# A long convolution whose images overlap, channel by channel, and its group norms computed one layer earlier

## What was changed

Four things change.

- In `norm_gelu_add`, which ends each image of the deformable layer, VectorE takes statistics of the finished pieces (16 `bn_stats` an image) and keeps mean and variance of each partition in `kept`.
- `image_norms` no longer reads the images: it works on `kept` alone, and puts four rows for each image (mean, reciprocal deviation, and the factor and term of the added input) in DRAM.
- `toep` is loaded by ScalarE's queue in eight transfers, beside the first transform of image 0.
- The first transform of image b+1 is done inside the last phase of image b: piece q of its spectrum overwrites piece q of image b's, once that is turned. Four `tiles` become two `tiles` for the next image and two `outs`, in which input, scaled input and sum of a piece of image b stand one after the other.

The core of the diff:

```diff
+            def statistics(k):
+                for i in range(k, k + 2):
+                    dve.wait_ge(s["added"], i + 1)
+                    last = nc.vector.bn_stats(st["raw"][:, i, :], out(i).rearrange("p r w -> p (r w)"))
+                if k == 14:
+                    last.then_inc(s["chain"], 1)
...
                 if k >= 2:
                     sum_pieces(k - 2)
+                if k >= 4:
+                    statistics(k - 4)
             sum_pieces(14)
+            statistics(12)
+            statistics(14)
+            dve.wait_ge(s["chain"], 12)
+            link(dve, s["chain"], 13, nc.vector.bn_aggr(st["mv"][:], st["raw"][:].rearrange("p k s -> p (k s)")))
+            nc.vector.tensor_copy(t.kept[:, bass.ds(t.b, 1), :].rearrange("p b k -> p (b k)"), st["mv"][:])
...
+        def load_x(sp, b, q):
+            if q >= 2:
+                sp.wait_ge(s["rows_done"], 2 * (q - 1))
+            both(sp, tiles[:, q % 2], src[b][:, 4 * q:4 * q + 4, :], x_in[q % 2])
+
+        def normalise(dve, q):
+            dve.wait_ge(x_in[q % 2], 32 * (q // 2 + 1))
+            if q == 0:
+                dve.wait_ge(norms_in, 16)
+            nc.vector.tensor_tensor(tiles[:, q % 2], tiles[:, q % 2], row(0, q), ALU.subtract).then_inc(s["centred"], 1)
+            dve.wait_ge(s["centred"], q + 1)
+            nc.vector.tensor_tensor(tiles[:, q % 2], tiles[:, q % 2], row(1, q), ALU.mult).then_inc(s["scaled"], 1)
...
                     for q in range(NQ + 1):
                         if q < NQ:
                             if q >= 2:
-                                sp.wait_ge(s["out_set"], q - 1)
-                            both(tiles[:, q % 2], src[b][:, 4 * q:4 * q + 4, :], raw_in[q % 2])
+                                sp.wait_ge(stored[q % 2], 32 * (q // 2))
+                            both(sp, outs[:, q % 2], src[b][:, 4 * q:4 * q + 4, :], raw_in[q % 2])
+                            if nxt is not None:
+                                load_x(sp, nxt, q)
                         if q >= 1:
                             sp.wait_ge(s["out_set"], q)
-                            both(dst[b][:, 4 * q - 4:4 * q, :], tiles[:, 2 + (q - 1) % 2], stored[(q - 1) % 2])
+                            both(sp, dst[b][:, 4 * q - 4:4 * q, :], outs[:, (q - 1) % 2], stored[(q - 1) % 2])
...
+                        if nxt is not None and g in (4, 8):
+                            normalise(dve, g // 4 - 1)
...
                     for q in range(NQ):
                         dve.wait_ge(s["turn_done"], q + 1)
                         if q >= 1:
...
                         nc.vector.tensor_copy(turned[:, 1, :], p2[:, q % 2, 1, :]).then_inc(s["turn_copied"], 1)
                         if q >= 1:
                             output(q - 1)
+                        if nxt is not None and 2 <= q + 1 < NQ:
+                            normalise(dve, q + 1)
                     output(NQ - 1)
...
+                        if nxt is not None and q >= 1:
+                            copy_rows(act, q - 1)
...
                         last.then_inc(s["back_done"], 1)
+                        if nxt is not None:
+                            forward(pe, q)
```

More of the change, by code:

```diff
@@ L1251, with deformable_conv @@
 RING = 5
-def deformable_conv(nc, a, scratch):
+def deformable_conv(nc, a, scratch, kept):
     with ExitStack() as ctx:
@@ L1257, in deformable_conv @@
         t = Parts()
-        t.a, t.scratch = a, scratch
+        t.a, t.scratch, t.kept = a, scratch, kept
         t.images = [sb(f"df_x{i}", [P, 68, W + 4]) for i in range(2)]
@@ L1948, with long_conv @@
 PARTS = (6.28125, 0.00193023681640625, 5.066394805908203e-06, 3.968374517882012e-09)
-def long_conv(nc, a, scratch):
+def long_conv(nc, a, scratch, kept):
     kernel_table(nc, a, scratch)
[L1953 to L1969, removed]
+    norm_rows = nc.dram_tensor("norm_rows", (B, 4, C), F32, kind="Internal").ap()
+    image_norms(nc, a, kept, norm_rows)
+    convolve_images(nc, a, scratch, norm_rows)
 def reduce_angle(nc, step, x, t):
@@ L2159, in kernel_table, with image_norms, _ @@
         clear(nc, [loaded, chain, pe_s, act_s, stored])
-def image_norms(nc, a, scratch, norms, toep, toep_in):
+def image_norms(nc, a, kept, norm_rows):
     with ExitStack() as ctx:
         sb, ps, sem = allocators(nc, ctx)
[L2166 to L2177, removed]
-        with nc.Block() as block:
+        rows = sb("in_rows", [P, B, 4])
+        dev = sb("in_dev", [P, B, 4])
+        pair = sb("in_pair", [P, P])
+        bias = sb("in_bias", [C, 1])
+        ident = sb("in_ident", [C, C])
+        turned = sb("in_turned", [4 * B, C])
+        pm = ps("in_pm", [P, 512])
+        consts, chain, mean_done, var_done, root_done, turn_done, stored = (sem("in_" + n) for n in ("consts", "chain", "mean_done", "var_done", "root_done", "turn_done", "stored"))
+        with nc.Block() as block:
+            @block.sync
+            def _(sp):
+                sp.dma_start(pair[:], a["pair"]).then_inc(consts, 16)
+                sp.dma_start(bias[:], a["bias3"].rearrange("a c -> c a")).then_inc(consts, 16)
+                sp.dma_start(ident[:], a["ident"][0:C, 0:C]).then_inc(consts, 16)
+                sp.wait_ge(chain, 14)
+                sp.dma_start(norm_rows.rearrange("b k c -> (b k) c"), turned[:]).then_inc(stored, 16)
+                sp.wait_ge(stored, 16)
+            @block.tensor
+            def _(pe):
+                pe.wait_ge(consts, 48)
+                nc.tensor.matmul(pm[:, 0:B], pair[:], kept[:, :, 0], start=True, stop=True).then_inc(mean_done, 1)
+                pe.wait_ge(chain, 3)
+                nc.tensor.matmul(pm[:, B:2 * B], pair[:], dev[:, :, 1], start=True, stop=True).then_inc(var_done, 1)
+                pe.wait_ge(chain, 13)
+                nc.tensor.transpose(pm[0:4 * B, 64:64 + C], rows[0:C].rearrange("p b k -> p (b k)"), ident[:]).then_inc(turn_done, 1)
+            @block.scalar
+            def _(act):
+                act.wait_ge(chain, 4)
+                nc.scalar.activation(dev[:, :, 3], dev[:, :, 2], ACT.Sqrt).then_inc(root_done, 1)
@@ L2179, in _ @@
             @block.vector
             def _(dve):
[L2181 to L2240, removed]
@@ L2243, in convolve_images, with step @@
-def convolve_images(nc, a, scratch, norm_rows, toep, toep_in):
+                count = [0]
+                def step(ins):
+                    count[0] += 1
+                    link(dve, chain, count[0], ins)
+                dve.wait_ge(mean_done, 1)
+                step(nc.vector.tensor_copy(rows[:, :, 0], pm[:, 0:B]))
+                step(nc.vector.tensor_tensor(dev[:, :, 0], kept[:, :, 0], rows[:, :, 0], ALU.subtract))
+                nc.vector.tensor_tensor(dev[:, :, 0], dev[:, :, 0], dev[:, :, 0], ALU.mult).then_inc(var_done, 1)
@@ new lines, in _ @@
+                dve.wait_ge(var_done, 1)
+                step(nc.vector.tensor_tensor(dev[:, :, 1], dev[:, :, 0], kept[:, :, 1], ALU.add))
+                dve.wait_ge(var_done, 2)
+                step(nc.vector.tensor_scalar(dev[:, :, 2], pm[:, B:2 * B], EPS, None, ALU.add))
+                dve.wait_ge(root_done, 1)
+                step(nc.vector.reciprocal(dev[:, :, 0], dev[:, :, 3]))
+                step(nc.vector.tensor_tensor(dev[:, :, 1], dev[:, :, 0], dev[:, :, 0], ALU.mult))
+                step(nc.vector.tensor_tensor(dev[:, :, 1], dev[:, :, 1], dev[:, :, 2], ALU.mult))
@@ new lines, in _ @@
+                step(nc.vector.tensor_scalar(dev[:, :, 1], dev[:, :, 1], -0.5, 1.5, ALU.mult, ALU.add))
+                step(nc.vector.tensor_tensor(rows[:, :, 1], dev[:, :, 0], dev[:, :, 1], ALU.mult))
+                step(nc.vector.tensor_scalar(rows[0:C, :, 2], rows[0:C, :, 1], bias[:, 0:1], None, ALU.mult))
+                step(nc.vector.tensor_tensor(rows[0:C, :, 3], rows[0:C, :, 0], rows[0:C, :, 2], ALU.mult))
+                step(nc.vector.tensor_scalar(rows[0:C, :, 3], rows[0:C, :, 3], -1.0, None, ALU.mult))
@@ L2246, in convolve_images @@
+                step(nc.vector.tensor_scalar(rows[0:C, :, 2], rows[0:C, :, 2], 1.0, None, ALU.add))
+                dve.wait_ge(turn_done, 1)
+                step(nc.vector.tensor_copy(turned[:], pm[0:4 * B, 64:64 + C]))
+        clear(nc, [consts, chain, mean_done, var_done, root_done, turn_done, stored])
+def convolve_images(nc, a, scratch, norm_rows):
     NQ, NG, F4 = C // 4, H // 4, 4
@@ L2248, in convolve_images @@
         sb, ps, sem = allocators(nc, ctx)
+        toep = sb("lc_toep", [P, NF, W])
         spec = sb("ci_spec", [P, 2, H, C])
-        tiles = sb("ci_tiles", [P, 4, 4, W])
+        tiles = sb("ci_tiles", [P, 2, 4, W])
+        outs = sb("ci_outs", [P, 2, 4, W])
         turned = sb("ci_turned", [P, 2, 512])
@@ L2254, in convolve_images @@
         ident = sb("ci_ident", [P, P])
-        bias = sb("ci_bias", [P, C])
         nb = sb("ci_nb", [P, 4, C])
@@ L2258, in convolve_images @@
         p2 = ps("ci_p2", [P, 2, 2, 512])
```

(141 more changed lines are left out.)

## The computation

```python
def _gn(v, G=32, eps=1e-5):
    B_, C_, H_, W_ = v.shape
    g = v.reshape(B_, G, C_ // G, H_, W_)
    m = jnp.mean(g, axis=(2, 3, 4), keepdims=True)
    s = jnp.var(g, axis=(2, 3, 4), keepdims=True)
    return ((g - m) / jnp.sqrt(s + eps)).reshape(v.shape)
...
    # layer 3, input (B, C, H, W) is _gn(x); fh, fw = 2 * H, 2 * W
    k_f = jnp.fft.rfftn(k, s=(fh, fw), axes=(1, 2)) / (fh * fw)
    u_f = jnp.fft.rfftn(input, s=(fh, fw), axes=(2, 3))
    yc = jnp.fft.irfftn(u_f * k_f[:, None], s=(fh, fw), axes=(2, 3))[..., :H, :W]
    out = yc + input * bias[:, :, None, None]
```

## The kernel as it stood

| what | value |
|---|---|
| median of 3 runs | 11010.98 us (10997.25 to 11025.08) |
| the profiled execution's own time | 11003.56 us |
| its span | 11001.8 us |
| PE busy | 7760.9 us (71%) |
| DVE busy | 6566.7 us (60%) |
| POOL busy | 4749.3 us (43%) |
| ACT busy | 2175.5 us (20%) |
| DVE operation on a 128x512 piece of the convolution (four lines of code) | 684 to 691 ns |
| POOL operation on such a piece (two lines of code) | 1043 and 1044 ns |

### One profiled run, no edit

How to read it: one execution, slowest core, us unless ns; L and a number is a source line. 1 busy time by engine, 2 the same in 40 slices (tenths; PEclk the granted TensorE clock), 3 DMA queues, 4 the chain that set the end, 5 groups by cost and what they waited for, 6 DMA issues and landing times. The chain is left out here.

```text
span 11001.8 us, 103480 instructions
## 1 busy us (share of the span) xinstructions
PE 7760.9 (71%) x34531; PEld 4060.5 (37%) x34532; DVE 6566.7 (60%) x9187; ACT 2175.5 (20%) x3130; POOL 4749.3 (43%) x2911
## 2 busy tenths in 40 slices
PE   4777757878676577677956849395779793287877
PEld 3556535565322232222322212131223231166666
DVE  3666512212487788778857858385788795533333
ACT  1333323323200100001111101110110111123232
POOL 0000166767011111167866848386678793011212
PEclk8777767878888888888978979597889896599999
DMA  4333344443222222210001020200100103722222
GB/s 82 62 62 62 102 118 115 102 103 102 61 57 58 60 58 56 60 33 19 13 21 35 1 55 1 52 4 24 31 16 17 32 1 90 148 67 72 72 67 75
DMA packets 635367, 622.87 MB, mean 57 GB/s; under 512 B 129818, under 2 KB 516037, under 8 KB 629784
## 3 DMA queue, kind: packets, MB, share of 16 engines
q1 hardware_dynamic: 595532, 563.86, 22.9%
q0 software_dynamic: 37408, 43.07, 1.7%
q10 hardware_dynamic: 1928, 9.47, 0.3%
HBM read 455.06 MB, written 161.12 MB: 56 GB/s over the span
## 5 line engine op out<-in xcount | busy, mean ns | idle before, releaser
L1618 POOL TENSOR_TENSOR df_work<-df_work 128x1024 f32<-128x1024 f32 (+1 forms) x1280 | 3075.7, 2403 | 774.5 <-DVE df_work L1677 555.1
L1677 DVE TENSOR_TENSOR df_work<-df_pmix,df_x 128x1024 f32<-128x1024 f32 (+1 forms) x1664 | 1888.7, 1172 | 359.1 <-PE df_pmix L1543 354.7
L1543 PE MATMUL df_pmix<-df_work,df_mix 32*128 32x512 f32 x6400 | 1376.5, 680 | 282.8 <-DVE df_work L1645 201.4
L1517 PE MATMUL df_pa<-df_x,df_field_taps 128*114 128x512 f32 x2304 | 1177.0, 632 | 188.3 <-PEq L43 93.0
L1174 POOL TENSOR_TENSOR sm_prod<-sm_prod,sm_raws 128x512 f32<-128x512 f32 x128 | 222.6, 1739 | 1526.8 <-DVE sm_prod L1166 1526.8
L1543 PEld LDWEIGHTS df_pmix<-df_work,df_mix 32*128 32x128 f32 x6400 | 394.9, 192 | 1212.1 <-DVE df_work L1677 755.5
L2307 POOL TENSOR_TENSOR ci_tiles<-ci_tiles,ci_nb 128x512 f32<-128x512 f32 x128 | 133.5, 1043 | 1513.6 <-DMA ci_tiles<-map_x 1513.6
L1531 PE MATMUL df_pspread<-df_fields,df_spread 115*128 115x512 f32 x1536 | 771.6, 641 | 0.0
L1517 PEld LDWEIGHTS df_pa<-df_x,df_field_taps 128*114 128x114 f32 x2304 | 371.6, 181 | 938.0 <-issue 910.6
L1108 PE MATMUL sm_conv<-sm_x,sm_w 128*128 128x512 f32 x1280 | 600.4, 616 | 135.4 <-DVE sm_prod L1166 109.2
L467 POOL DMA_INDIRECT fu_gathered<-embedding_table,fu_idx x512 | 493.1, 963 | 238.2 <-issue 226.6
(11 more groups left out here) (469 smaller groups left out, 12581.8 us busy)
## 6 DMA issues: line engine op xcount, KB each, us to landing
ci_tiles<-map_x SPq DMA_DIRECT2D x512, 128.0 KB, 2.7
df_x<-map_x SPq DMA_DIRECT2D x18, 2112.0 KB, 20.6
fm_x<-arg_x SPq DMA_DIRECT2D x18, 2080.0 KB, 21.3
row_gathered<-arg_x SPq DMA_DIRECT2D x72, 512.0 KB, 11.3
in_x<-map_x SPq DMA_DIRECT2D x18, 2048.0 KB, 21.8
sm_x<-map_x SPq DMA_DIRECT2D x16, 2080.0 KB, 21.0
fu_x<-arg_x SPq DMA_DIRECT2D x16, 2048.0 KB, 18.9
fu_work<-arg_x SPq DMA_DIRECT2D x256, 128.0 KB
```

The lines of the kernel that those rows point to most:

```text
L1517: last = nc.tensor.matmul(t.pa[0:FIELDS, :], t.field_taps[:, tap, :], x[:, 1 + 4 * k + ky:5 + 4 * k + ky, 1 + kx:1 + kx + W], start=(tap = ...
L1543: last = nc.tensor.matmul(t.pmix[:, (STEPS * k + j) % 2, i, :], t.mix[part][row:row + STRIP, e, :], t.coefs[row:row + STRIP, part, :], sta ...
L1618: nc.gpsimd.tensor_tensor(acc, acc, product(k, j), ALU.add).then_inc(s["pool_added"], 1)
L1677: nc.vector.tensor_tensor(out, src, shifted(k, row, col, distance, len(which)), ALU.mult).then_inc(s["mix_read"], 1)
```

## A guess before measuring

In the fourth layer no engine is full; chains of transfers through SyncE's in-order queue set the pace. 11011 - 205 + 80 + 315 = 11201, put at 11210 us since more transfers share the queues; range 11110 to 11300 us.

## Timing with the edit

Change in run time: +3.0%.

The changed kernel takes 11330.18 us, the median of 4 runs (11317.64 to 11344.66), against 11010.59 us for the kernel before on the same chip. The ratio is 1.0298, with a 95% interval of 1.0283 to 1.0314: it is slower by some 320 us.

The account below looks back on a forecast made before the run.

Parts of the forecast that it names:

- the ring: Merged last phase: each piece one serial loop of store, raw transfers, next image's load and VectorE work, about 10.7 us.
- The first term: End of the layer before: 16 statistics of 0.69 us an image, on VectorE finishing last, add 80 us in all.
- The second term: Kernel table's store to first product: 341 us become about 20 for norms and 115 for shifted table, 205 saved.
- the third term: Last phases of eight images, with first transforms merged in: 1253 us against 938, so 315 us lost.
- store issued and landed: In each piece of the merged last phase, on SyncE's queue: 0.1 + 0.7 + 2.4 us.
- two raw transfers issued: In each piece of the merged last phase, on SyncE's queue: 1.4 us.
- transfers of the next image issued and landed: In each piece of the merged last phase: the second x transfer issued and landed, 0.7 + 2.7 us.
- VectorE: normalise twice, copy, output: VectorE's share of each piece in the merged last phase: 2.6 us.
- The opposite case: Last phase: loads run ahead of VectorE, a piece costs six issues, 4.2 to 5 us; near 10650 us; faster: 0.09.
- The rival: Merged phase: six transfers, VectorE beside GpSimd, lower TensorE clock make pieces dear; posed with the experiments, no chance given.

## Looking back

### Why the prediction was right about the way and wrong about the size

**The main cause.** The kernel became slower because the new order closes a ring around each piece of four channels: the sum of a piece must be stored before the raw input can be loaded into its tile, the next image's load stands behind that in SyncE's in-order queue, and VectorE stops for this load before it may form the next sum. A turn of the ring took 11.79 us on the mean of 98 turns (14 in each of 7 images), and the time from first product to end rose by 472 us. With nothing moved but the next image's load, ahead of the wait for the store, a turn took 7.91 us and the kernel 10956.5 us instead of 11330.2. With nothing moved but the normalising, one piece later, it took 6.61 us and the kernel 10853.1 us, below the kernel before (11004.1). Work, tiles and transfers were the same in all three.

**The three terms.** The prediction added three differences to the time before, in us:

| term | forecast | measured |
|---|---|---|
| statistics at the end of the layer before | +80 | +76.2 |
| store of the kernel table to first product | -205 | -207.2 |
| last phases of eight images | +315 | +471.9 |

The first term held: VectorE did finish its block last (in the seventh image its last operation ended 1.0 us before TensorE began the next image). That the two numbers lie 4 us apart is in part luck. The three kernels of the experiments, the changed one with a single edit each, have the same code up to this point, and in their profiled executions the stretch was 73.6, 85.0 and 106.0 us longer than before.

The second term held in size, by luck. It had put about 20 us for the small norms and 115 us for the shifted table *beside* the first transform. The small norms took 15 us, and the table had landed 66 us after its first issue (9363.1 to 9429.4 us). But ScalarE, whose queue was busy with the table's eight issues for 55.45 us, must also copy the pieces of the first transform: it made its first copy at 9426.3 and its last ended at 9480.6 us. The two ran mostly one behind the other, and their sum came to the 134.0 us between store and first product.

**The step that failed** is the size of one turn of the ring: the prediction made it "about 10.7 us" (its terms add to 10.6), and 11.79 were measured. On 98 turns that is 107 of the 157 us that the third term lacked. The parts, as means of the 98 turns:

| part of a turn (us) | forecast | measured |
|---|---|---|
| store issued and landed | 3.2 | 3.46 |
| two raw transfers issued | 1.4 | 1.65 |
| transfers of the next image issued and landed | 3.4 | 3.58 |
| VectorE: normalise twice, copy, output | 2.6 | 3.12 |

The largest error is VectorE's share, and nearly all of it is one operation: the first of the two that normalise, a subtraction, took 1.16 us in place of 0.69, since it stood still beside an addition on GpSimd (shown in the last section). The prediction took VectorE's times from a kernel in which this did not happen, and put the term at nothing. Where the next image is loaded first, so that the subtraction was not stretched, the same share was 2.64 us in one piece of the trace (9611.29 to 9613.93 us). The other three parts are small gaps at each hand-over, such as 0.18 us between two pairs of transfers, which were left out. The remaining 50 us are the images' products with the gaps around them: a period of 245.0 less 14 turns leaves 79.9 us where the forecast had 74, and the last image took 142.5 us from its first copy to the end instead of 133. The range, 11110 to 11300, took no account of a chain that is passed 98 times, in which 0.3 us of error is 29 us.

**The opposite case** that the prediction gave, loads that run ahead of VectorE so that a piece costs no more than its issues, and a time near 10650 us, did not come about in the change. Normalising one piece later goes that way, and ends at 10853 us, as there the queue's wait for the store remains and makes a piece 6.61 us, not 4.2 to 5.

**The rival**, that six transfers a piece, VectorE beside GpSimd and the lower clock of TensorE cost the time, falls as the main cause. All transfers stayed in both reordered kernels. With the normalising one piece later the DMA traffic of the phase rose from 65 to 113 GB/s while a transfer still landed 2.5 to 2.7 us after its issue, and the granted clock rose from 0.79 to 0.98. A part of the rival is real: VectorE beside GpSimd cost 0.47 us in a turn (1.16 less 0.69 us, mean of 98), 46 us in all. But with the normalising one piece later the subtraction was still stretched (1.03 us on the mean of 128, as against 1.05 in the change), and that kernel was 477 us faster.

**What the overlap is worth.** Undone, with the small tiles kept and the first transform as a block of its own, the kernel took 11185.4 us. By its trace the tiles and the extra block cost 42.4 us an image against the kernel before, and the merged ring 22.8 more. With the ring opened by the later normalising an image takes 175.3 us, against 179.8 before: the overlap then gains 4.5 us on each of seven images, 31 us. The last image, which has no next one but the small tiles, takes 142.3 us to the end where it took 127.3, so 16 us of the gain are left, and most of that kernel's lead comes from the norms. The norms' half of the change was not run alone; its worth is read from the traces, as what the second term gave less what the first cost: 207.2 - 76.2 = 131 us in the change, some 98 us in the kernel with the later normalising.

### What to carry to other kernels

When a phase is merged into another, follow one buffer all the way round and add up the turn: who must finish before this load, and what stands ahead of it in its queue. A load that depends on nothing belongs ahead of a wait in an in-order queue, and an operation that may block on a transfer belongs as late as its consumer allows, not in front of the next result. Busy shares do not show such a ring, since every engine in it is idle most of the time; an operation before which its engine idles for the same 8.6 us each time does.

The Trainium skill, "DMA: Bandwidth & Descriptors", section "Rules for kernel authors", puts it as issuing a DMA early and waiting on its semaphore late. The runs agree: issuing the next image's load ahead of the wait for a store gained 374 us, and waiting for it one piece later 477.

### What the runs showed of the hardware

A VectorE subtraction with both inputs in SBUF, the on-chip memory of the tiles, stood still while GpSimd added, and GpSimd's addition was not slowed. Between 9560 and 9700 us the subtraction of the changed kernel took 1225 ns in the mean (groups of instructions on VectorE: busy us, mean ns, idle before and what ended it):

```profile
L2273 DVE TENSOR_TENSOR ci_tiles<-ci_tiles,ci_nb 128x512 f32<-128x512 f32 x12 | 14.7, 1225 | 105.1 <-DMA ci_tiles<-map_x 105.1
L2275 DVE TENSOR_TENSOR ci_tiles<-ci_tiles,ci_nb 128x512 f32<-128x512 f32 x11 | 7.6, 692 | 0.4
```

The same view of the kernel that loads the next image first:

```profile
L2273 DVE TENSOR_TENSOR ci_tiles<-ci_tiles,ci_nb 128x512 f32<-128x512 f32 x14 | 9.7, 692 | 73.8 <-DMA ci_tiles<-map_x 73.8
```

There GpSimd works while VectorE forms the output, and the subtraction takes 692 ns. The output operation, which has one input in PSUM (TensorE's result memory), keeps its 0.68 us beside GpSimd (at most 0.69 us in any of its 128).

In one piece of the changed kernel's trace GpSimd's addition ran from 9614.21 to 9615.25, and the subtraction that began at 9614.71 ended 0.55 us behind it. This holds throughout the changed kernel. Of its 128 subtractions 98 began during such an addition, 0.14 to 0.69 us into it, and each ended 0.54 or 0.55 us behind the addition's end, 1162 ns long in the mean; the other 30 took 686 ns. The additions kept their 1.04 us, as in the kernel before. The Trainium skill, "SBUF — State Buffer", section "Who interferes with whom", says that a tensor_tensor with both inputs in SBUF contends with GpSimd's reads; the trace agrees, with 1225 against 692 ns.
